# Row maxima of attention searched with 32-row stacks built on chip, and six expert steps placed into the first search of the third layer

### What does this kernel compute?

```python
# L2: 16 heads of s = 8, 1024 tokens a core, no mask
keys = jnp.einsum('bthk,hik->bthi', xd, tokeys) * scale
queries = jnp.einsum('bthk,hik->bthi', xd, toqueries) * scale
dot = jnp.einsum('bqhs,bkhs->bhqk', queries, keys)
attn = jax.nn.softmax(dot, axis=-1)
out = jnp.einsum('bhqk,bkhs->bqhs', attn, values).reshape(b, t, e)
...
# L3: the same 16 heads of 8, a causal mask, 512 queries a core
scores = jnp.einsum('bhqd,bhkd->bhqk', q, k) * scale
scores = jnp.where(causal[None, None], -jnp.inf, scores)
attn = jax.nn.softmax(scores, axis=-1)
...
# experts of either layer (two of 64 to a block of 128 rows in L2; wider in L3)
act = jax.nn.silu(g) * u
y = jnp.einsum('teh,te->th', jnp.einsum('tei,ehi->teh', act, down_proj), combine)
```

### What was edited?

- The search no longer reads the 72-row stacks. `Finders` keeps only 2 of 3 bf16 parts and lays their 4 products as 32 rows. Two heads, and for each the two halves of the keys, fill the 128 rows. These stacks are made on chip: a matmul with a 0/1 matrix picks the rows (2 matmuls for a piece of queries, 4 for one of keys), ScalarE or VectorE copies the bank to SBUF. In L2 there are 24 such pieces and in L3 16; a quarter is made in the projection stage, and the others in the lead, one after each search tile, through the `score` banks.
- A slot of `ring` is two banks (1024 keys), filled by two matmuls on different 32-row groups and read by one reduce; the second reduce that joined two halves is gone. `ring` is 2 slots, `score` 2 banks.
- The 72-row stacks serve the scores alone, in two buffers loaded one pass ahead, not all at the start; the second is loaded after the maxima of the lead have been moved. `wide` and the expert weights come in pieces. The mask of L3 is loaded with that layer's weights.
- `LEAD_PLAIN` goes from (4, 1, 20) to (4, 8, 4): six of 16 expert steps of L2 fall into the lead.

```diff
 class Ring:
-    def __init__(self, ps, sem, size, entries):
-        self.banks, self.size = ps("ring", [P, size, CH]), size
+    def __init__(self, ps, sem, size, slots):
+        self.banks, self.size = ps("ring", [P, size, 2 * CH]), size
...
 class Stacks:
-        self.k = sb("kst", [ROWS + NPART, NH, L], BF16)
-        self.q = sb("qst", [ROWS + NPART, NH, queries], BF16)
+        self.k = sb("kst", [ROWS + NPART, 2, GH, L], BF16)
+        self.q = sb("qst", [ROWS + NPART, 2, GH, CH], BF16)
...
+class Finders:
+    SLICES = 4
+    def __init__(self, io, sb, sem, queries):
...
+        self.q, self.k = sb("fq", [P, NH // 2, queries], BF16), sb("fk", [P, NH // 2, CH], BF16)
+        self.sel = sb("fsel", [P, 2, 6, P], BF16)
...
+        self.entries = [(g, j, c) for g in range(NH // 2) for j, n in ((0, self.chunks), (1, 1)) for c in range(n)]
+        self.first = len(self.entries) // 4
+    def product(self, pe, i, bank):
+        g, j, c = self.entries[i]
+        rows, odd = slice(32 * (g // 2), 32 * (g // 2) + 32), g % 2
+        if j == 0:
+            terms = [(a, a, c) for a in range(2)]
+        else:
+            terms = [(2 + 2 * k + a, a, k) for k in range(2) for a in range(2)]
+        for n, (kind, a, k) in enumerate(terms):
+            mm = pe.matmul(bank, self.sel[rows, odd, kind, :], self.parts[j][rows, a, k * CH:(k + 1) * CH],
+                           start=(n == 0), stop=(n == len(terms) - 1))
+        mm.then_inc(self.mm, 1)
...
+    def tensor_late(self, pe, i, banks):
+        if i - self.first >= 2:
+            pe.wait_ge(self.by_scalar, self.taken(i - 2))
+        self.product(pe, i, banks[:, (i - self.first) % 2, :])
+    def scalar_late(self, act, i, banks):
+        act.wait_ge(self.mm, i + 1)
+        act.activation(self.target(i), banks[:, (i - self.first) % 2, :], ACT.Copy).then_inc(self.by_scalar, 1)
...
-LAST_PAUSE = 4
+LAST_PAUSE = 2
+TURN = 2
-LEAD_PLAIN = (4, 1, 20)
+LEAD_PLAIN = (4, 8, 4)
 LEAD_ROTARY = (4, 2, 3)
...
                 order.append(("rows",))
+            if late_stacks:
+                order.append(("stack", late_stacks.pop(0)))
             if lead_start <= found <= lead and found % lead_slot == 0:
                 order.append(("slot", lead_weight))
...
-    tiles = []
-    for qt in range(QC):
-        for half in range(2):
-            end = min((half + 1) * CH, (qt + 1) * STEP if causal else L)
-            if end > half * CH:
-                tiles.append((qt, half, half * CH, end))
+    tiles = [(qt, (qt + 1) * STEP if causal else L) for qt in range(QC)]
-    RING, NSC = 3, 3
+    RING, NSC = 2, 2
...
-                if causal:
-                    load(sp, mask_in, [(mask[:, :, :], io["mask"])])
-                stacks.load(sp, 1)
-                router.sync_store(sp)
-                for hg in range(2, NG):
-                    stacks.load(sp, hg)
-                router.spread(sp)
-                side.load(sp, EARLY_PARTS, len(side.w_in))
-                for e in order:
-                    if e[0] == "sum" and e[2] == KT - 1:
-                        store(e[1])
+                router.sync_store(sp)
+                router.spread(sp, 0)
+                side.load(sp, EARLY_PARTS, min(EARLY_PARTS + 2, PARTS))
+                sp.wait_ge(mrow_in[GH - 1], 16)
+                stacks.load(sp, 1)
+                side.load(sp, EARLY_PARTS + 2, min(EARLY_PARTS + 4, PARTS))
+                for it in range(NPASS):
+                    store(it)
+                    if it + 2 < NPASS:
+                        stacks.load(sp, it + 2)
...
                 def find(i):
...
-                    mm = pe.matmul(slot[:, 0:k1 - k0], qst[0:ROWS, h, q0:q0 + P], kst[0:ROWS, h, k0:k1],
-                                   start=True, stop=True)
+                    for k0 in range(0, end, CH):
+                        row = 64 * odd + 32 * (k0 // CH)
+                        mm = pe.matmul(slot[:, k0:min(k0 + CH, end)], finders.q[row:row + 32, g, q0:q0 + P],
+                                       finders.k[row:row + 32, g, 0:min(CH, end - k0)], start=True, stop=True)
...
-                    dve.tensor_reduce(mx[:, hh, qt, half:half + 1], slot[:, 0:k1 - k0], AX.X,
-                                      ALU.max).then_inc(ring.emptied, 1)
-                    if tile == tiles[-1]:
-                        ring.wait_emptied(dve, entry)
-                        if n >= GH:
-                            dve.wait_ge(mparts_ready, n - GH + 1)
-                        dve.tensor_reduce(mxf[:, hh, :], mx[:, hh, :, :], AX.X, ALU.max).then_inc(max_ready, 1)
+                    dve.tensor_reduce(mxf[:, hh, qt:qt + 1], slot[:, 0:end], AX.X, ALU.max).then_inc(ring.emptied, 1)
```

More of the change, by code:

```diff
@@ L348, in _ @@
                 router.sync_store(sp, front)
-                router.spread(sp)
+                for c in range(NC):
+                    router.spread(sp, c)
                 sp.wait_ge(bc_rows_ready, NC)
@@ L1467, in __init__ @@
         self.turned, self.rows_ready, self.rows_out = sem("turned"), sem("rows_ready"), sem("rows_out")
-        self.wide_in, self.max_ready = sem("wide_in"), sem("r_max_ready")
+        self.wide_in, self.max_ready = [sem(f"wide_in{c}") for c in range(tokens // CH)], sem("r_max_ready")
     def sync_store(self, sp, banks=None):
@@ L1816, in __init__, with load_queries, load_keys @@
         self.io, self.scratch, self.queries = io, scratch, queries
-        self.k = sb("kst", [ROWS + NPART, NH, L], BF16)
-        self.q = sb("qst", [ROWS + NPART, NH, queries], BF16)
-        self.loaded = [sem(f"stacks{hg}") for hg in range(NH // GH)]
+        self.k = sb("kst", [ROWS + NPART, 2, GH, L], BF16)
+        self.q = sb("qst", [ROWS + NPART, 2, GH, CH], BF16)
+        self.loaded = [sem(f"stacks{b}") for b in range(2)]
         self.ones_in = sem("ones_in")
         self.count = (NPART + NPART * NPART) * 16
-    def load_queries(self, queue, hg):
-        heads, queries, rows = slice(hg * GH, (hg + 1) * GH), self.queries, NPART * HD
-        src = bass.AP(self.scratch[0].tensor, hg * GH * queries, [[NH * queries, rows], [1, GH * queries]])
+    def load_queries(self, queue, it):
+        (qc, hg), queries, rows = divmod(it, NH // GH), self.queries, NPART * HD
+        src = bass.AP(self.scratch[0].tensor, hg * GH * queries + qc * CH,
+                      [[NH * queries, rows], [queries, GH], [1, CH]])
         for b in range(NPART):
[L1828 to L1833, removed]
+            queue.dma_start(self.q[b * rows:(b + 1) * rows, it % 2, :, :], src).then_inc(self.loaded[it % 2], 16)
+    def load_keys(self, queue, it, part):
+        hg = it % (NH // GH)
         src = bass.AP(self.scratch[1].tensor, (part * HD * NH + hg * GH) * L, [[NH * L, HD], [1, GH * L]])
@@ L1836, in load_keys, with load @@
             rows = slice((part * NPART + b) * HD, (part * NPART + b + 1) * HD)
-            queue.dma_start(self.k[rows, heads, :].rearrange("r h t -> r (h t)"), src).then_inc(self.loaded[hg], 16)
-    def load(self, queue, hg):
-        self.load_queries(queue, hg)
+            queue.dma_start(self.k[rows, it % 2, :, :].rearrange("r h t -> r (h t)"), src
+                            ).then_inc(self.loaded[it % 2], 16)
+    def load(self, queue, it):
+        self.load_queries(queue, it)
         for part in range(NPART):
-            self.load_keys(queue, hg, part)
+            self.load_keys(queue, it, part)
@@ L1874, in scalar, with project_plain @@
         act.wait_ge(self.ready, 1)
-def project_plain(nc, weights, xn, vst, scratch, stacks, router, side):
+def project_plain(nc, weights, xn, vst, scratch, stacks, finders, router, side):
     with stage(nc, "p2") as (sb, ps, sem):
@@ L1883, in project_plain @@
         feat, xd = router.wide[:, 0:2, :], router.wide[:, 2, :]
-        split = Split(sb, sem, scratch, (L, L), [router.wide[:, 3 + j, :] for j in range(2)])
+        split = Split(sem, scratch, (L, L), [router.wide[:, 3 + j, :] for j in range(2)], finders.parts)
         values = Values(vst, sem)
@@ L1888, in project_plain @@
         plog = ps("plog", [P, router.TT, router.E])
+        slices = [pq[:, j, c * CH:(c + 1) * CH] for j in range(2) for c in range(NC)]
         d_mm, qk_mm, v_mm = sem("d_mm"), sem("qk_mm"), sem("v_mm")
@@ L1915, in _ @@
                 mm.then_inc(v_mm, 1)
+                pe.wait_ge(qk_ready, 2)
+                for j in range(2):
+                    pe.wait_ge(split.hi[j], 1)
+                    pe.wait_ge(split.mid[j], 1)
+                finders.tensor_first(pe, slices)
             @block.scalar
@@ L1947, in _, with project_rotary @@
                 values.gpsimd(pool)
-def project_rotary(nc, weights, xn, xn_own, x, x_own, vst, scratch, stacks, router, side):
+def project_rotary(nc, weights, xn, xn_own, x, x_own, vst, scratch, stacks, finders, router, side):
     DC = RotaryWeights.DC
@@ L1975, in project_rotary @@
         pair = p_query[:, :, :].rearrange("p a t -> p (a t)")
```

(65 more changed lines are left out.)

135 lines of the change are left out of this document (93 added, 42 removed).

### What does the profiler show before the change?

One profiled execution on the slowest core, in us unless ns is written; L12 is line 12 of the kernel. 1 busy time (PEld: TensorE's weight loads), 2 busy tenths in 40 slices (PEclk: granted clock), 3 DMA queues, 4 the chain that ended last, 5 costly groups with the idle time before them and its releaser, 6 DMA issues. The chain is left out here.

```text
span 1196.1 us, 12397 instructions; the slowest of 8 cores (1181.5 to 1196.1 us)
## 1 busy us (share of the span) xinstructions
PE 1016.5 (85%) x3970; PEld 416.4 (35%) x3970; DVE 697.9 (58%) x1157; ACT 485.5 (41%) x848; POOL 251.8 (21%) x402
## 2 busy tenths in 40 slices
PE   7956667898999999999983759999998546999994
PEld 4312223563333444344451112333332232344431
DVE  5789998683333334333334728888893364666623
ACT  4564344304224333433332126666667231145451
POOL 0147663500000000000000113233321011533321
PEclk8988999888888999999996559999999888899997
DMA  5313220407000000000016920000000257300000
GB/s 110 75 42 110 70 82 7 124 1 246 4 0 1 0 1 1 0 1 1 0 28 159 167 57 6 6 6 6 6 6 5 70 131 198 134 1 6 6 5 16
DMA packets 23177, 56.63 MB, mean 47 GB/s; under 512 B 8753, under 2 KB 11434, under 8 KB 20834
## 3 DMA queue, kind: packets, MB, share of 16 engines
q1 hardware_dynamic: 21576, 55.68, 17.8%
q0 software_dynamic: 1536, 0.16, 0.1%
HBM read 50.86 MB, written 3.23 MB: 45 GB/s over the span
## 5 line engine op out<-in xcount | busy, mean ns | idle before, releaser
L2394 DVE TENSOR_REDUCE a_mx<-a_ring 128x1 f32<-128x512 f32 x352 | 218.6, 659 | 71.8 <-PE a_ring L2300 56.2
L2360 ACT ACTIVATE a_prob<-a_score 128x512 f32<-128x512 f32 (+3 forms) x384 | 184.6, 548 | 119.5 <-PE a_score L2317 79.7
L1366 DVE TENSOR_TENSOR f_hid<-f_pw,f_sg 128x512 f32<-128x512 f32 x160 | 106.9, 688 | 207.7 <-PE f_pw L1214 106.2
L1307 ACT ACTIVATE f_sg<-f_pg 128x512 f32<-128x512 f32 x162 | 96.3, 597 | 200.1 <-PE f_pg L1254 200.0
L2300 PE MATMUL a_ring<-e_kst,e_qst 72*128 72x512 bf16 x352 | 139.5, 408 | 31.6 <-DMA e_qst<-scratch2q 19.1
L2317 PE MATMUL a_score<-e_qst,e_kst 75*128 75x512 bf16 (+3 forms) x384 | 132.7, 361 | 25.1 <-DMA e_qst<-a_mrow 19.7
L1223 PE MATMUL f_acc<-f_hid,f_late 128*128 128x512 f32 x216 | 114.7, 615 | 0.2 <-DVE f_hid L1366 0.2
L1254 PE MATMUL f_pg<-xn,f_late 128*128 128x512 f32 x216 | 112.8, 604 | 1.9 <-ACT f_sg L1307 1.9
L2334 PE MATMUL a_acc<-a_prob,vst 128*32 128x512 f32 (+3 forms) x768 | 93.8, 561 | 0.0
L1856 POOL MEMSET vst<- 128x2048 f32 x2 | 3.6, 1804 | 418.6 <-POOLq L64 418.6
L1761 POOL TENSOR_TENSOR e_hid<-e_prod,wide 128x512 f32<-128x512 f32 x48 | 60.9, 1270 | 122.8 <-DVE e_prod L1740 93.2
(11 more groups left out here) (348 smaller groups left out, 1307.8 us busy)
## 6 DMA issues: line engine op xcount, KB each, us to landing
ms_c_sb<-c_table SPq DMA_DIRECT2D x16, 512.0 KB, 4.3
e_w<-in_e_w SPq DMA_DIRECT2D x10, 768.0 KB, 11.0
f_late<-in_e_w SPq DMA_DIRECT2D x6, 1152.0 KB, 13.7
wide<-table SPq DMA_DIRECT2D x24, 256.0 KB, 14.7
e_early<-in_e_w SPq DMA_DIRECT2D x3, 1152.0 KB, 10.3
e_kst<-scratch2k SPq DMA_DIRECT2D x36, 64.0 KB
e_qst<-scratch2q SPq DMA_DIRECT2D x12, 192.0 KB
e_kst<-scratch3k SPq DMA_DIRECT2D x36, 64.0 KB
```

Of the source, the lines that this page charges most:

```text
L1307: act.activation(sg[:, k % BUF, :], pg[:, k % 2, :], ACT.Silu).then_inc(sg_ready, 1)
L1366: dve.tensor_tensor(hid[:, k % BUF, :], pw[:, r % QUAD, :], sg[:, k % BUF, :], ALU.mult).then_inc(hid_ready, 1)
L2360: act.activation(prob[:, g % 2, hh, lows[g]:CH], score[:, n % NSC, 0:CH - lows[g]], ACT.Exp, scale=scale).then_inc(prob_ready, 1)
L2394: dve.tensor_reduce(mx[:, hh, qt, half:half + 1], slot[:, 0:k1 - k0], AX.X, ALU.max).then_inc(ring.emptied, 1)
```

### How long did it take before?

| what | value |
|---|---|
| time, median of 3 runs | 1205.56 us (1198.82 to 1207.04) |
| profiled execution | 1197.85 us, its span on the slowest core 1196.1 us |
| spans of the 8 cores | 1181.5 to 1196.1 us, mean granted clock 0.898 to 0.910 |
| busy over the span | PE 85%, DVE 58%, ACT 41%, POOL 21% |
| 680 to 700 us (L2, between search and first scores) | PE 2.47 us busy of 20, granted clock 0.59 and 0.50 |
| 740 to 860 us (passes of L2) | PE 100%, granted clock 1.00; DVE 81% to 89% busy in steps of 20 us |
| L3, wait of PE's first search matmul for `a_mask` | 9.5 us |
| 1010 to 1020 us (lead of L3) | PE 2.72 us busy of 10, DMA engines fully busy |
| 1050 to 1130 us (passes of L3) | PE 100%, granted clock 1.00; DVE 65% to 67% busy |

### What was predicted before the run?

TensorE was taken to bound L2's passes, VectorE close behind. Seven passes save 20 us (partly steps moved to the lead), L2's lead 15, L3 8, and two score banks give back about 3: 1165 us, range 1138 to 1195.

### What happened to the run time?

The edit cost 4.1% of the run time.

The changed kernel takes 1250.76 us (median of 4 runs, 1248.6 to 1255.76) against 1202.19 us before (4 runs, 1197.87 to 1207.04). The ratio is 1.0411 with a 95% interval of 1.0354 to 1.0468: slower by about 4%, where 3% faster was forecast. Some executions of any of these kernels run with a lower granted clock on half of the cores and take up to some 10% longer; the ratios, and the times given for the experiments, leave those out.

A forecast was written before the change was run, and what follows sets the result against it.

The forecast's parts named there:

- TensorE sets the pace of L2's passes, VectorE close behind: Passes of L2: TensorE bounds them with VectorE near; a pass of about 28 us should fall by some 3 us.
- the tally of 160 us of TensorE work in 180 us: L2, 720 to 900 us: 44 us search, as much for scores, 44 us sums, 28 us for eleven expert steps.
- Two score banks instead of three give back about 3 us: Score banks in PSUM: having two in place of three was to cost about 3 us of the gain.
- Overlapping row groups save 0.22 us a pair, 3.5 us a pass: L2's passes: two search matmuls on different 32-row groups overlap, if they behave like the sums' 32-column groups, saving TensorE 0.22 us a pair.
- A reduce over 1024 takes 1.2 us against 1.3 us and a gap: Search reduces: one over 1024 was estimated at 1.2 us, against 1.3 us plus a gap.
- The lead of L2 gains 15 us net: Lead of L2: shorter waits, less 48 picking matmuls and expert steps partly at half clock, net minus 15 us.
- The wait for the stacks' trip through DRAM: Lead of L2: TensorE's 19.1 us wait for the stacks was to shrink.
- The wait of 17.5 us behind bulk loads: Lead of L2: TensorE's wait for the maxima to be moved behind bulk loads was to nearly go.
- The picks themselves: Lead of L2: 48 picking matmuls were to cost 10 us at full clock.
- L3 gains 8 us: L3: the mask's 9.5 us goes, overlap saves 5 us, picking costs 8 us: minus 8 us.
- The mask's wait of 9.5 us: L3: the 9.5 us for the mask was to go.
- The strongest way to the other side: Whole kernel: no row-group overlap, TensorE stalls, half-clock picking on the path, about 1220 us; slower by over 1% had 0.06.

### Why was the prediction wrong?

The change was forecast to save 3% (1165 us) and cost 4% (1250.76 us against 1202.19). The main cause is the trade of PSUM banks. Wide slots for the search, two banks to a slot, took one of the three banks that hold scores until ScalarE has read them, and that alone, put into the kernel before as its only edit, lengthened the passes of L2 from 195.1 to 212.1 us and those of L3 from 96.1 to 101.7 us: 22.6 of the 55.4 us by which one core's span grew. The exponentials no longer kept up with TensorE's order, and the gain that should have paid for it, two search matmuls side by side in the array, was eaten by what each change of array tiling costs.

The growth on that core can be laid out along a chain of kernels, from the one before to the one after. The terms are differences between neighbours in the chain, so they add up whatever their causes are, and another order of the steps could share them out otherwise.

- 22.6 us: the third score bank taken out.
- 11.4 us: two wide slots in place of three single banks, with 72-row matmuls kept (L2's passes 212.1 to 216.3, L3's 101.7 to 108.9). Some 3 us of it is a lower granted clock in L3's last pass, and L3's passes hold one expert step more.
- 4.7 us: everything else in the passes, with as many expert steps in L2's and two more in L3's (216.3 to 217.5, and 108.9 to 112.4). On a core that stayed at full clock L2's passes fell, by 3.2 us, to 213.1.
- 8.6 us net: five expert steps put into the lead of L2 (24.2 us more up to the first copy of sums, which has seven steps ahead of it in place of three, and 15.6 fewer in the passes).
- -2.6 us: the rest of L2's lead (104.0 to 101.4 us from the projection to the first copy of sums).
- 10.3 us: L3 ahead of its first copy.
- 0.4 us: elsewhere.

Point by point:

- *TensorE sets the pace of L2's passes, VectorE close behind.* Right for the kernel before, though the tally of 160 us of TensorE work in 180 us left out the borders between array tilings: a group of sums took 1.0 us from start to start where the tally gave it 0.86, and the score ahead of it 0.31 us in place of 0.22, some 12 us over the 51 groups. In the kernel after, the chain from score to exponential and back set it: TensorE's weight loads for scores waited 59.1 us on exponentials between 740 and 960 us. The Trainium skill, TensorEngine Tiling (Array Packing), section PSUM Bottleneck, warns that tiling speeds up TensorE but not the emptying of PSUM. Here the emptying did set the pace, by those 59.1 us, but the lost bank brought that about, as tiling had saved TensorE only about 3 us in L2's passes.
- *Two score banks instead of three give back about 3 us.* This is the step that failed most: "back" was meant as a loss, and the loss was 22.6 us. What ScalarE does while TensorE adds up for 1.0 us has to be covered by scores made ahead. A group of four scores and a sum took 2.46 us with three banks, with ScalarE idle for 0.39 us of it, and 2.95 us with two, with ScalarE idle for 0.78 us.
- *Overlapping row groups save 0.22 us a pair, 3.5 us a pass.* They did overlap, and the saving did not come. Two 32-row matmuls together took 0.32 us, and the score ahead of them rose from 0.22 to 0.31 us, because every change of array tiling costs about 0.1 us. At full clock the pairs were worth 3.2 us over 90 pairs, the passes of L2 with 72-row matmuls in wide slots (216.3 us) less those with 32-row pairs (213.1 us). With single banks, and each 32-row matmul standing alone between others, L2's passes took 224.1 us, and 194.7 us with the same matmuls on all 128 rows. The price could be read in the trace before: a score ahead of the 32-column sums took 0.31 us, and one ahead of a search matmul 0.22.
- *A reduce over 1024 takes 1.2 us against 1.3 us and a gap.* The size was right (1.22 us in L2), but it bought nothing: with wide slots and wide reduces on 72-row matmuls, L2's passes took 216.3 us, against 212.1 us with the third score bank taken out and nothing else.
- *The lead of L2 gains 15 us net.* From the projection to the first copy of the sums it lost 21.6 us. The wait for the stacks' trip through DRAM did not shrink the path, since the picks' copies on VectorE delayed the router and with it the stage barrier, to 655.6 us. The wait of 17.5 us behind bulk loads (13.0 us on the core read here) did go, and the expert steps, in part at a granted clock of 0.50, took its place. With five of them taken back out of the lead this stretch was 24.2 us shorter and the passes 15.6 us longer; on a core whose passes ran at full clock throughout, 18.8 and 11.3 us. The picks themselves were priced at 10 us at full clock; taken out of L2's lead they freed about 4 us there and lengthened the projection stage by 12.6 us.
- *L3 gains 8 us.* It lost 26.6 us. The mask's wait of 9.5 us went, but from the projection of L3 to its first search matmul the time stayed (27.9 and 28.8 us), as the barrier took its place. In the passes the score bank and the wide slots cost up to 12.8 us, and the passes hold three expert steps more, which had stood in the lead. The 10.3 us ahead of the first copy, with three steps fewer, also stand in a kernel with old banks and 128-row search (130.4 us against 120.6). With all picks moved ahead of the barrier that stretch kept its length (129.4 us), as the time up to the first search matmul grew by 10.4 us and the rest fell by 11.9 us. So picks of 10 to 12 us could be the whole of it, but the granted clock was lower too (0.82 on average from the first search matmul to the first copy, 0.92 before), and no kernel did without the picks. Which of picks, clock and load order it is stays open.
- *The strongest way to the other side* named row groups that do not overlap, stalls by two score banks and wide slots, and picking at half clock, and gave 1220 us, with 6% for slower by over 1%. The stalls came true and were priced too low. The row groups did overlap, and lost their gain at the borders, which neither way had named; the picks were a small part in L2.

### What carries over to other kernels?

When a change takes a PSUM bank from a stream, draw one period of that stream with the smaller number: what the producer can put ahead must cover the longest thing that it does in between, here the sums. A matmul in a part of the array pays at each border with matmuls of another shape, so pairs of it gain next to nothing here (0.03 us each) and single ones lose; longer runs of it were not tried. A wait that disappears from the list is only a gain if nothing, above all a stage barrier, ends at the same time behind it.

### What did the runs show of the hardware?

- A change between full-height and 32-row matmuls of 512 columns adds about 0.1 us at full clock at each border (0.22 to 0.32 us between starts), in both directions; over 180 search matmuls standing alone the difference to 128-row ones was 29.4 us.
- TensorE was granted a clock of 0.50 from 715 to 735 us of the kernel after while its busy time was 10.00 of each 10 us. What kept it there was not tried.
- In one execution of the changed kernel, cores 4 to 7 were granted 1.00 from 280 to 320 us, where cores 0 and 1 were granted 0.81; cores 4 to 7 reached L2 some 18 us sooner (610.5 us on core 5, 628.6 us on core 1).
